# Normalising product of the rows from GpSimd to VectorE, with the root steps in two turns and the last groups of two tiles and one

## What was changed

VectorE normalises the rows of all tiles, and GpSimd only writes them. The 13 root steps of a group run in the first two turns (seven and six) behind its last tile, and its rows follow, two in the second turn and two in the third. The last three tiles form a group of two and a group of one; the roots and rows of the two are worked out ahead of the last tile's residual. One semaphore counts the rows of all tiles, and a wait in `add_residual` for the slot's earlier row is gone.

```diff
--- before.py
+++ after.py
@@ -423,7 +423,6 @@
         s_mom = sem("row_moments_ready")
         s_root = sem("row_roots_ready")
         s_row = sem("rows_normalised")
-        s_last = sem("last_rows_normalised")
         s_gv = sem("gate_value_ready")
         s_sg = sem("gate_silu_ready")
         s_av = sem("activations_ready")
@@ -480,7 +479,7 @@
         BANK_O, BANK_P, BANK_L, BANK_R = (6, 6, 6, 0), (6, 6, 6, 2), (6, 6, 6, 4), (7, 7, 7, 5)
 
         GROUPS = [range(k, k + 4) for k in range(0, TILES - 3, 4)]
-        GROUPS = GROUPS + [range(GROUPS[-1].stop, TILES)]
+        GROUPS = GROUPS + [range(GROUPS[-1].stop, TILES - 1), range(TILES - 1, TILES)]
         ROOT_STEPS = 13
         GROUP_OF = {k: i for i, t in enumerate(GROUPS) for k in t}
 
@@ -1454,8 +1453,6 @@
 
                 slot = k % SLOTS
                 dve.wait_ge(s_yy, k + 1)
-                if k >= SLOTS:
-                    dve.wait_ge(s_row, k - SLOTS + 1)
                 V.tensor_tensor(sum_row[:, slot, :], ps[:, 7, 0:D], h_row[slot][:, D:2 * D], ALU.add
                                 ).then_inc(s_yr, 1)
                 dve.wait_ge(s_yr, k + 1)
@@ -1491,22 +1488,33 @@
                 slot = k % SLOTS
                 dve.wait_ge(s_root, GROUP_OF[k] + 1)
                 V.tensor_scalar(sum_row[:, slot, :], sum_row[:, slot, :], mv_row[:, slot, 0:1],
-                                root_row[:, slot:slot + 1], ALU.subtract, ALU.mult).then_inc(s_last, 1)
-
-            for k in range(TILES + 2):
+                                root_row[:, slot:slot + 1], ALU.subtract, ALU.mult).then_inc(s_row, 1)
+
+            def roots_and_rows(k):
+
+                for group in GROUPS[:-2]:
+                    turn = k - 2 - group[-1]
+                    if turn in (1, 2):
+                        for i in range(7 * turn - 7, min(7 * turn, ROOT_STEPS)):
+                            root_step(group, i)
+                    if turn in (2, 3):
+                        for t in group[2 * turn - 4:2 * turn - 2]:
+                            finish_row(t)
+
+            for k in range(TILES + 1):
                 if k < TILES:
                     weigh_values(k)
                 if k > 1:
                     add_residual(k - 2)
-                for group in GROUPS[:-1]:
-                    turn = k - 2 - group[-1]
-                    if turn > 0:
-                        for i in range(5 * turn - 5, min(5 * turn, ROOT_STEPS)):
-                            root_step(group, i)
-            for i in range(ROOT_STEPS):
-                root_step(GROUPS[-1], i)
-            for k in GROUPS[-1]:
-                finish_row(k)
+                roots_and_rows(k)
+            roots_and_rows(TILES + 1)
+            for group in GROUPS[-2:]:
+                if group[-1] == TILES - 1:
+                    add_residual(TILES - 1)
+                for i in range(ROOT_STEPS):
+                    root_step(group, i)
+                for k in group:
+                    finish_row(k)
 
 
         @block.gpsimd
@@ -1582,27 +1590,15 @@
                         in_=zz[b % 2][:, r, :], in_offset=None).then_inc(s_scat[b % 2], 16)
 
 
-            def finish_row(k):
-
-                slot = k % SLOTS
-                pool.wait_ge(s_root, GROUP_OF[k] + 1)
-                G_.tensor_scalar(sum_row[:, slot, :], sum_row[:, slot, :], mv_row[:, slot, 0:1],
-                                 root_row[:, slot:slot + 1], ALU.subtract, ALU.mult).then_inc(s_row, 1)
-
             def scatter_tile(k):
                 slot = k % SLOTS
-                if k in GROUPS[-1]:
-                    pool.wait_ge(s_last, k - GROUPS[-1][0] + 1)
-                else:
-                    pool.wait_ge(s_row, k + 1)
+                pool.wait_ge(s_row, k + 1)
                 G_.indirect_dma_start(out=out_rows,
                                       out_offset=bass.IndirectOffsetOnAxis(ap=h_row[slot][:, 2 * D:DR].bitcast(U32), axis=0),
                                       in_=sum_row[:, slot, :], in_offset=None, bounds_check=NB * T - 1,
                                       oob_is_err=False).then_inc(s_yst[slot], 16)
 
             for k in range(TILES):
-                if k not in GROUPS[-1]:
-                    finish_row(k)
                 scatter_tile(k)
```

## What the kernel has to compute

```python
def _layernorm(x, axis=-1, eps=1e-05):
    m = jnp.mean(x, axis=axis, keepdims=True)
    v = jnp.var(x, axis=axis, keepdims=True)
    return (x - m) / jnp.sqrt(v + eps)

x = _layernorm(x + _L0_attn_ref(x, ...))
# _L0_ffn_ref:
x2 = x + _attn(x, ...)
h = layernorm(x2) * ln2_w + ln2_b
e = argmax(h @ router_w)                     # one of 4 experts for each row
gate, value = split(h @ expert_wv[e], 2)     # 128 -> 2 * 512
y = silu(gate) * value @ expert_proj[e]      # 512 -> 128
x = _layernorm(x + (x2 + y))
```

## Where the time went without the edit

| | |
|---|---|
| median of three executions | 904.19 us (903.94 to 912.92) |
| profiled execution, its own time | 903.7 us |
| its span | 901.9 us |
| busy TensorE / VectorE / ScalarE / GpSimd | 84% / 70% / 45% / 18% of the span |
| idle time of TensorE before its up products, 780 to 902 us | 0.0 us in 120 products |
| normalising products on GpSimd, 780 to 902 us | 32 of 799 ns |
| indirect writes on GpSimd, 780 to 902 us | 35 of 1058 ns |

### One profiled run, no edit

The page is one execution under the profiler, slowest core; times in us unless marked ns, Lnnn a source line. Parts: engine busy times, 40 slices in busy tenths (PEclk is TensorE's granted clock), DMA queues, the critical chain, the costliest instruction groups (busy, mean ns, idle before and its releaser), DMA issues.

```text
span 901.9 us, 16458 instructions
## 1 busy us (share of the span) xinstructions
PE 758.9 (84%) x6104; PEld 447.2 (50%) x6104; DVE 634.5 (70%) x1467; ACT 408.4 (45%) x541; POOL 159.2 (18%) x160
## 2 busy tenths in 40 slices
PE   2666976788999999999999999999897741999990
PEld 1642753445555554555545555555564540666660
DVE  4667478586888888888888888888625562456662
ACT  2111112502666666666666666666534210555540
POOL 4103402210000000000000000000122334045665
PEclk9787997855999999999999999999966755999995
DMA  4012302533056311222112321200010113212200
GB/s 139 1 47 63 124 0 62 169 96 49 20 103 120 51 38 22 44 50 51 33 23 50 51 40 28 36 3 3 3 36 15 45 58 109 68 33 69 66 22 20
DMA packets 21898, 46.40 MB, mean 51 GB/s; under 512 B 5545, under 2 KB 14684, under 8 KB 19776
## 3 DMA queue, kind: packets, MB, share of 16 engines
q1 hardware_dynamic: 18912, 38.04, 18.9%
q0 software_dynamic: 2656, 6.31, 2.0%
q10 hardware_dynamic: 256, 1.05, 0.4%
HBM read 28.72 MB, written 15.95 MB: 50 GB/s over the span
## 4 chain that ended last, share of the span: by engine, by line
PE 66%; DVE 19%; issue 7%; POOL 4%; ACT 1%; DMA 1%; SPq 1%; POOLq 0%; DVEq 0%; ACTq 0%
PE ps L742 14%; PE ps L794 13%; PE ps L954 7%; PE ps L767 6%; DVE mx L1297 6%; PE ps L615 6%; PE ps L752 5%; PE ps L689 4%; PE ps L973 3%; PE ps L774 3%; DVE mxb L1297 3%; DVE hc L1255 2%; PE ps L859 1%; POOL h_sorted L1580 1%; PE ps L844 1%
## 5 line engine op out<-in xcount | busy, mean ns | idle before, releaser
L1085 ACT ACTIVATE pT<-ps 128x1024 f32<-128x1024 f32 (+1 forms) x320 | 283.4, 939 | 175.5 <-PE ps L774 127.7
L1297 DVE TENSOR_REDUCE mx<-ps 128x1 f32<-128x512 f32 (+2 forms) x448 | 265.8, 647 | 51.7 <-PE ps L752 30.4
L742 PE MATMUL ps<-ks,qs 64*128 64x512 f32 (+3 forms) x768 | 208.5, 442 | 11.4 <-DVE mx L1297 4.6
L742 PEld LDWEIGHTS ps<-ks,qs 64*128 64x128 f32 x768 | 100.7, 194 | 151.3 <-DVE mx L1297 95.5
L794 PE MATMUL ps<-pT,vs 128*32 128x512 f32 (+3 forms) x1536 | 161.3, 508 | 0.1
L767 PE MATMUL ps<-qs,ks 64*128 64x512 f32 (+3 forms) x768 | 129.1, 393 | 1.3 <-ACT pT L1085 1.3
L1297 DVE TENSOR_REDUCE mxb<-ps 128x2 f32<-128x256 f32 (+2 forms) x192 | 106.7, 598 | 17.7 <-PE ps L752 11.6
L752 PE MATMUL ps<-mask_q,half_b 64*128 64x128 bf16 (+1 forms) x768 | 87.0, 249 | 0.0
L1561 POOL COPY vs<-v_all 128x288 f32<-128x288 f32 x16 | 7.3, 459 | 429.8 <-PE ps L794 429.8
L767 PEld LDWEIGHTS ps<-qs,ks 64*128 64x128 f32 x768 | 70.9, 193 | 17.3 <-issue 9.5
L954 PE MATMUL ps<-w_exp,hT_t 128*128 x140 | 67.7, 607 | 1.5 <-ACT hT_t L1118 1.5
(11 more groups left out here) (195 smaller groups left out, 830.3 us busy)
## 6 DMA issues: line engine op xcount, KB each, us to landing
qs<-q_parts SPq DMA_DIRECT2D x60, 128.0 KB
ks<-k_parts SPq DMA_DIRECT2D x120, 64.0 KB
h_row<-h_sorted SPq DMA_DIRECT2D x35, 128.5 KB, 2.1
q_parts<-part SPq DMA_DIRECT2D x8, 512.0 KB
k_parts<-part SPq DMA_DIRECT2D x8, 512.0 KB
xt<-in_L_attn_x_dram SPq DMA_DIRECT2D x4, 512.0 KB, 4.5
w_exp<-in_L_ffn_expert_wv_dram SPq DMA_DIRECT2D x4, 512.0 KB, 9.2
w_exp<-n_L_ffn_expert_proj_dram SPq DMA_DIRECT2D x4, 256.0 KB, 10.0
```

Source lines behind the costliest of these rows:

```text
L742: last = mm(ps[:, ring_bank(n, 2 * k + r), a * nk:(a + 1) * nk], qs[g][rows(h, KZ), h // 2, t * P:(t + 1) * P], ks[g][rows(h, KZ), h // 2, ...
L1085: A(pT[k % 4][:, 0:w].rearrange("p (r q) -> p r q", r=2), ps[:, pair:pair + 2, 0:w // 2], ACT.Exp, scale=SCALE).then_inc(s_ex, 1)
L1297: V.tensor_reduce(to[:, heads[0] % 2, at:at + m, col], ps[:, ring_bank(n, idx), 0:m * nk].rearrange("p (h k) -> p h k", h=m), AX_X, ALU.ma ...
```

## Timing with the edit

The changed kernel takes 897.78 us (median of 20 executions, 894.14 to 906.94); the kernel before takes 906.09 (901.02 to 913.32, 20 executions beside them). The medians lie 8.3 us apart and the means 7.0. The profiled executions, one of each kernel, have spans of 894.4 and 901.9 us, 7.5 apart.

A forecast was written before the change was run, and what follows sets the result against it. It took TensorE to bound the expert stage, then GpSimd's queue, with VectorE's serial tail as the new end. The last write ending near 891.3 instead of 896.1, put at 4.5 us less, plus an unchanged 5.8 behind, gave 899.7 us, 8 in 10 897.6 to 902.6.

The forecast's parts named there:

- GpSimd's queue: At the end, a tile takes about 2.8 us with its product, 1.29 for a write alone; tiles 28 to 31: 5.2, not 11.
- What bounds the stage: Expert stage: TensorE sets the pace, 3.16 us a tile; VectorE's added 1.9 us per four tiles, 11.2 of 12.6, fits beside it.
- The slow way that it named: Expert stage: collisions with writes make VectorE's products some 2 us late in eight groups, time near 915; slower by over 1%: 0.04.
- the new end: After the last tiles, VectorE's tail cuts the gain: last row near 889.5 us, last write ending near 891.3 instead of 896.1.
- VectorE's serial tail: Rows of tiles 28 to 31, steps and rows of 32 and 33, residual of 34, thirteen more steps, last row; ready near 889.5.
- The thirteen added steps: Second set of root steps, for tile 34 in VectorE's tail after its residual: 2.5 us added.
- collisions with indirect writes: VectorE's tail: some delay allowed, as a step under the write of 880.28 took 0.85 us where its like take about 0.17.
- Sooner roots: Root steps in two turns of seven and six instead of five, five and three bring roots sooner; no separate size given.
- Within 1%: Whole kernel: the changed time lies within 1% of the time before; chance 0.91.

## Review

### Why the prediction was right, and which term was off

**The main cause.** The kernel ended on GpSimd's queue, and a tile's turn in that queue fell from 2.7 to 1.29 us when the normalising product left it. Before, GpSimd got the roots for the first four of its last eight products at 870.2 us and from there on never waited for VectorE again; it took up tile 28 at 881.41, 1.3 us after that tile's roots were ready (880.10), and began its last write at 895.13, 10.45 us after VectorE had finished the last row (884.68). After, it is idle for 6.6 us ahead of tile 28 and writes seven tiles from 879.93 to 887.65. With the product moved alone the distance from the last weighing to the last write fell from 21.45 to 15.26 us, against 14.22 with the whole change. With a product of the same size put back on GpSimd, into a tile that nobody reads, it rose from 14.22 to 20.17, and the time went back to 0.9986 of the kernel before (0.9952 to 1.0021).

**What bounds the stage: right.** The prediction held that TensorE sets the pace through the expert tiles and that VectorE has room for the rows. In 69 us of the stage TensorE was busy for 69.00 us before and after, while VectorE went from 42.52 to 48.67. For four tiles, 12.6 us, that is 1.1 us more and 8.9 in all. The prediction had 1.9 more and 11.2 in all, a sum for which it showed no rows; the room was larger than it thought. The slow way that it named, rows and steps held up so long that TensorE waits, did not occur.

**GpSimd's queue: right in kind.** The prediction read 2.8 us for a turn with product (most take 2.71) and 1.29 for a write alone, and said that tiles 28 to 31 would need about 5.2 us instead of 11. They needed 5.15 (879.93 to 885.08), against 11.14 before.

**The step that failed: the size and the owner of the new end.** The prediction let VectorE's serial tail end last: last row near 889.5, end of the last write near 891.3 instead of 896.1, put at 4.5 us less (by these two numbers it is 4.8). The last row was ready at 886.65 and the last write ended at 888.63, 7.5 us less. The thirteen added steps were sized well: 2.5 us forecast, 2.50 measured (883.80 to 886.30). Three other terms of that tail were too long. It added these steps and four rows to the old finish of 884.68, although the roots of tiles 28 to 31 were themselves done sooner (878.75 instead of 880.10). It took 0.46 us for a row, 1.9 for four, from three old rows that lay under GpSimd's writes and products (945, 497 and 461 ns); the 35 rows after took 314 to 347 ns each, and four in a row 1.12 us. And it allowed for collisions with indirect writes, of which the changed kernel shows none: its root steps take 0.19 us or less, also under a write. That is in part luck of the timing, since with the product moved alone seven steps and a row were held up under writes, by up to 0.25 us. One term it left out: the residual of tile 34 with its moments took 0.86 us of that tail (882.94 to 883.80). With those sizes the last row comes 1.0 us before the start of its write, so the seven writes of 1.29 set the end, not VectorE. The margin is small: at tile 28 a waiting GpSimd began its write 0.8 us after the row's end, and by that (an estimate) the last write could have begun only some 0.2 us sooner. That the queue is the limit shows when the last three tiles form one group: the last row is then ready 2 us sooner, and the end stays.

**The schedule.** Sooner roots were counted as part of the gain. Alone, with the product still on GpSimd, the new schedule brought the last write forward by 1.99 us (21.45 to 19.46), and the timed ratio of 0.9978 (0.994 to 1.0016) does not show a gain by itself. On top of the product it is worth 1.04 us (15.26 to 14.22). The two do not add up, 6.19 and 1.99 against 7.23 together. The lines suggest why: before, GpSimd came 1.3 us late to tile 28, and either change alone already ends this. With the product moved it is idle ahead of tile 28; with the schedule alone it waits there 0.60 us for the roots. So this lateness can be saved only once. Splitting the last three tiles into two and one is worth nothing: with one group of three and all else changed the distance was 14.23, in one execution. Its second set of thirteen steps even makes the last row later (886.65 against 884.69), hidden under GpSimd's writes.

**The time.** 899.7 was forecast from 904.19, a gain of 4.5 us or 0.5%; measured was 0.75% (0.54 to 0.97). "Within 1%" came true. That 897.78 lies in the range of 897.6 to 902.6, just above its lower end, is partly luck: the start of 904.19 was the median of three executions, that of the twenty beside the changed kernel is 906.09, and the measured ratio applied to 904.19 gives 897.4.

### What to carry to other kernels

An engine that keeps up through a stage, as GpSimd did before the change with a wait of 1.8 us in every 12.6, can still end it. What counts is its backlog when the pacing engine stops: read the time of one of its turns, product, wait and write together, and multiply by the tiles still waiting. When work moves off a queue at the end, work out both finishing times, the lighter queue's and the new owner's, from undisturbed durations, and take the later one.

### What the runs showed of the hardware

- An indirect write on GpSimd cost 0.98 us, and 1.29 from start to start, when its rows were ready. With a GpSimd product ahead on which it waits by a semaphore, the turn was 2.71: 0.80 for the product, 0.79 from its end to the write, 1.06 for the write, 0.06 to the next. The product's own time is less than three fifths of what taking it away saves (1.42).
- A 128 x 128 f32 normalising product took 0.34 us on VectorE and 0.80 on GpSimd.
- VectorE's small steps were held up under indirect writes both with a GpSimd product next in the queue and without one. With products there, the step at 880.62 in the kernel before took 0.85 us, and that at 883.54 with the product put back on GpSimd 0.68; both ended 0.12 us after the write did. With the product moved alone, and so with none on GpSimd, seven steps that began 0.64 to 0.76 us into a write took 0.22 to 0.34 us instead of 0.14 and ended with the write; a row that began 0.44 us into one took 0.59 us instead of 0.34. In the changed kernel the rows and the steps that overlapped a write kept their usual times (0.35 us at most for a row, 0.19 for a step). The Trainium skill, "SBUF — State Buffer", section "Who interferes with whom", says that GpSimd and a VectorE instruction in a two-port mode lock each other out, the second waiting for the whole of the first. The steps that ended with a write are of that kind by their look; but others, such as the step at 880.42 in the changed kernel, ran at full speed within a write (0.17 us, begun 0.50 us into it), and no run shows which mode each was in. What decides it, and what the waiting product adds, was not tried apart and stays open.
